# A new order of one pipeline pass of a graph and attention kernel: products, softmaxes and copies on three engines

**Profile.** One profiled execution on the slowest core, in us unless ns is written; L12 is line 12 of the kernel. 1 busy time (PEld: TensorE's weight loads), 2 busy tenths in 40 slices (PEclk: granted clock), 3 DMA queues, 4 the chain that ended last, 5 costly groups with the idle time before them and its releaser, 6 DMA issues.

```text
span 1147.7 us, 27154 instructions
## 1 busy us (share of the span) xinstructions
PE 1094.7 (95%) x9688; PEld 1017.5 (89%) x9688; DVE 908.8 (79%) x2735; ACT 888.4 (77%) x2733; POOL 387.0 (34%) x496
## 2 busy tenths in 40 slices
PE   5889999999999999999999999999999999999874
PEld 5778999999999999999999999999999999999863
DVE  2557788888888888888888888888888888888754
ACT  4457778888877887888778788877878887787664
POOL 1233244232333424233343323334333333432421
PEclk9999999999999999999999999999999999999987
DMA  8000000000000000000000000000000000000000
GB/s 268 20 19 20 20 2 29 29 29 29 28 27 3 24 27 27 27 27 27 11 16 27 27 27 27 27 20 8 27 27 27 27 27 27 0 18 20 10 11 28
DMA packets 27874, 32.34 MB, mean 28 GB/s; under 512 B 2694, under 2 KB 23434, under 8 KB 27578
## 3 DMA queue, kind: packets, MB, share of 16 engines
q1 hardware_dynamic: 27184, 31.47, 8.9%
q10 hardware_dynamic: 650, 0.34, 0.1%
HBM read 23.41 MB, written 8.39 MB: 28 GB/s over the span
## 4 chain that ended last, share of the span: by engine, by line
PE 91%; DVE 4%; ACT 2%; issue 1%; DMA 0%; POOL 0%; ACTq 0%; POOLq 0%; DVEq 0%
PE b L383 40%; PE d L383 15%; PE d L560 10%; PE d L534 5%; PE b L646 3%; PE d L436 3%; PE b L625 3%; PE b L523 2%; PE b L580 1%; PE b L599 1%; PE b L421 1%; PE b L424 1%; PE b L419 1%; PE b L487 1%; PE b L374 1%
## 5 line engine op out<-in xcount | busy, mean ns | idle before, releaser
L717 ACT ACTIVATE qk_p<-d,qk_max 128x128 f32<-128x128 f32 x512 | 179.3, 411 | 2.5 <-DVE qk_max L978 2.5
L879 POOL TENSOR_TENSOR h_res<-h_res,b_r 128x256 f32<-128x256 f32 x64 | 46.6, 748 | 304.2 <-ACT h_res L708 304.2
L383 PE MATMUL b<-wo_w_high,gat_gp_high 128*128 128x258 f32 x512 | 144.9, 283 | 2.5 <-DVE add_p L965 2.5
L856 POOL TENSOR_TENSOR vare<-mv,eps 128x2 f32<-128x2 f32 x96 | 62.2, 648 | 250.9 <-DVE mv L942 250.9
L383 PE MATMUL b<-wo_w_high,gat_gp_low 128*128 128x258 f32 x512 | 144.4, 282 | 0.0
L383 PE MATMUL b<-wo_w_low,gat_gp_high 128*128 128x258 f32 x512 | 144.1, 282 | 0.0
L727 ACT ACTIVATE wh<-d 128x1024 f32<-128x1024 f32 x64 | 65.6, 1025 | 93.2 <-PE d L383 93.2
L904 POOL TENSOR_TENSOR gat_gp_low<-gat_g,gat_gp_high 128x1024 fp32r<-128x1024 f32 x32 | 77.1, 2409 | 165.5 <-ACT gat_gp_high L803 165.5
L978 DVE CUSTOM_DVE_ANT_0 d<-d,mask 128x128 f32<-128x128 f32 x512 | 130.3, 328 | 2.0 <-issue 2.0
L560 PE MATMUL d<-add_pt,wh 128*128 128x128 f32 x1024 | 128.0, 278 | 3.2 <-ACT wh L727 3.2
L560 PEld LDWEIGHTS d<-add_pt,wh 128*128 128x128 f32 x1024 | 119.2, 192 | 10.6 <-issue 9.9
(11 more groups left out here) (182 smaller groups left out, 3576.6 us busy)
## 6 DMA issues: line engine op xcount, KB each, us to landing
x_in<-in_xT SPq DMA_DIRECT2D x32, 256.0 KB, 3.2
x_res<-in_x SPq DMA_DIRECT2D x32, 256.0 KB, 3.2
out_x<-out_s SPq DMA_DIRECT2D x32, 256.0 KB, 2.2
gat_g<-in_W_headsT SPq DMA_DIRECT2D x1, 1024.0 KB, 5.2
wh<-in_W_heads SPq DMA_DIRECT2D x2, 512.0 KB, 7.9
qk_p<-in_W_outT SPq DMA_DIRECT2D x1, 1024.0 KB, 11.1
shared<-in_W_out SPq DMA_DIRECT2D x1, 1024.0 KB, 13.5
qk_pt<-in_w SPq DMA_DIRECT2D x2, 256.0 KB, 9.0
```

Of the source, the lines that this page charges most:

```text
L383: mm = pe.matmul(dst, lhs[a][k], rhs[b][k], start=(k == 0 and i == 0), stop=(k == n - 1 and i == 2))
L717: a = act.activation(qk_p[:, r, ob, b, :], at(f"qk_scores_{half}")[:, j * P:(j + 1) * P], ACT.Exp, bias=mx[:, j:j + 1], scale=-1.0, accum_ ...
L856: pool.tensor_tensor(vare[:], var, eps[:], ALU.add).then_inc(vare_ready, 1)
L879: p = pool.tensor_tensor(h_res[:, b], h_res[:, b], b2_r[:], ALU.add)
```

**Timings so far.**

| what | value |
|---|---|
| median of 3 runs | 1150.6 us |
| profiled execution, its own time | 1149.9 us |
| its span in the profile | 1147.7 us |
| busy: TensorE / VectorE / ScalarE / GpSimd | 1094.7 / 908.8 / 888.4 / 387.0 us |
| one steady pass, 600.90 to 634.21 us | 33.31 us |
| busy in it: TensorE / VectorE / ScalarE / GpSimd | 33.31 / 28.03 / 27.36 / 11.70 us |
| TensorE busy from 0 to 100 us | 75.94 us |
| TensorE busy from 1066 to 1147 us | 53.72 us |

**Reference program.**

```python
def gat_heads(x, adj, W, a):                 # additive attention, 4 heads, then 1 head on their output
    Wh = einsum('bnf,hfo->bhno', x, W)
    e = leaky(f1(Wh, a)[..., None] + f2(Wh, a)[..., None, :])     # slope 0.01
    attn = softmax(where(adj > 0, e, -1e9), axis=-1)
    return einsum('bhnm,bhmo->bhno', attn, Wh)

def L0(x):
    h = elu(gat_heads(x, adj, W_heads, a_heads))                  # A
    out = elu(gat_heads(concat(h), adj, W_out, a_out))            # B
    y = relu(out @ w1 + b1) @ w2 + b2 + out                       # D
    return layernorm(y) * gamma + beta

def L1(h):                                                        # 8 heads of 32
    q, k, v = heads(h @ Wq.T + bq), heads(h @ Wk.T + bk), heads(h @ Wv.T + bv)
    attn = softmax(where(adj == 0, -inf, q @ k.T / sqrt(32)))     # C
    return (attn @ v) @ Wo.T + bo                                 # E

x = layernorm(x + L0(x)); x = layernorm(x + L1(x))
```

**Modification.** The order of the work of a pass changes on TensorE, ScalarE and VectorE. On TensorE the second wh product goes ahead of the transposes of the additive probabilities (p_t), and the product h_t moves from bank b7 to b6. On ScalarE the additive exponentials go from around the feed-forward activations to after the attention exponentials, the first attention exponentials go ahead of the copy of h_t, the second copy of wh goes ahead of the copies of p_t, and the rounding of the B output (gat2_high) goes from the end of a pass into the next one, between the two slopes. On VectorE the additive maxima, the second attention maxima, y2 and its statistics, the additive normalisation and gat2_low move accordingly. No operation is added or taken away.

```diff
-    ("ffn1", "b4", "D", "hid_high"), ("wh2_0", "b5", "B", "wh2_ready_0"), ("h_t", "b7", "D", "h_t_ready"),
+    ("ffn1", "b4", "D", "hid_high"), ("wh2_0", "b5", "B", "wh2_ready_0"), ("h_t", "b6", "D", "h_t_ready"),
...
                 if A:
                     wh_product(0)
+                    wh_product(1)
                     pe.wait_ge(dve_done["add_norm"], n_a)
                     for hp in range(HA // 2):
                         pe.wait_ge(*read(f"p_t_{hp}", it))
...
-                    wh_product(1)
...
+                if A:
+                    slope(0)
+                if D:
+                    act.wait_ge(dve_done["gat2_ready"], n_d)
+                    act.activation(gat2_gp[0][:], gat2_g, ACT.Copy).then_inc(act_done["gat2_high"], 1)
+                if A:
+                    slope(1)
...
-                if A:
-                    add_exp(0)
                 if D:
                     act.wait_ge(pe_done["ffn1_done"], n_d)
...
-                if A:
-                    add_exp(1)
+                if C:
+                    qk_exp(0)
                 if D:
                     act.wait_ge(pe_done["h_t_done"], n_d)
                     act.activation(h_res[:].rearrange("p b n -> p (b n)"), at("h_t")[:], ACT.Copy)\
                         .then_inc(act_done["h_t_ready"], 1)
-                if C:
-                    qk_exp(0)
+                if C:
                     qk_exp(1)
+                if A:
+                    add_exp(0)
+                    add_exp(1)
...
                 if A:
                     wh_copy(0)
+                    wh_copy(1)
                     for hp in range(HA // 2):
                         act.wait_ge(pe_done[f"p_t_done_{hp}"], n_a)
...
-                    wh_copy(1)
...
+                if A:
+                    leaky(0)
+                if D:
+                    dve.wait_ge(act_done["gat2_high"], n_d)
+                    dve.tensor_tensor(flat(gat2_gp[1][:], "k b n"), flat(gat2_g, "k b n"),
+                                      flat(gat2_gp[0][:], "k b n").bitcast(F32), ALU.subtract).then_inc(dve_done["gat2_low"], 1)
+                if A:
+                    leaky(1)
...
                 if C:
                     qk_minus_max(0)
+                    qk_minus_max(1)
...
+                if A:
+                    add_minus_max(0)
+                    add_minus_max(1)
...
+                if C:
+                    qk_sums(0)
+                    qk_normalise(0)
                 if A:
                     dve.wait_ge(act_done["add_exp_1"], n_a)
                     dve.reciprocal(add_rec[:], add_sum[:]).then_inc(dve_done["add_rec_ready"], 1)
```

More of the change, by code:

```diff
@@ L668, in body, with slope @@
                     act.wait_ge(prepared["b1_ready"], 1)
+                def slope(hp):
+                    act.wait_ge(pe_done[f"add_scores_done_{hp}"], n_a)
+                    act.activation(flat(add_p[:, 2 * hp:2 * hp + 2], "h b m"), at(f"add_scores_{hp}")[:], ACT.Copy,
+                                   scale=SLOPE).then_inc(act_done[f"slope_{hp}"], 1)
                 if A:
[L670 to L673, removed]
+                    slope(0)
[4 more added lines that the diff above has]
+                    slope(1)
                 if O:
@@ L690, in add_exp, with qk_exp @@
                     a.then_inc(act_done[f"add_exp_{hp}"], 1)
-                if A:
-                    add_exp(0)
+                def qk_exp(half):
+                    act.wait_ge(dve_done[f"qk_max_{half}"], n_c)
+                    mx = flat(qk_max[:, 2 * half:2 * half + 2], "r j")
+                    sums = flat(qk_sum[:, 2 * half:2 * half + 2], "r j")
+                    for j in range(2 * OB * G):
+                        r, ob, b = 2 * half + j // (OB * G), j // G % OB, j % G
+                        a = act.activation(qk_p[:, r, ob, b, :], at(f"qk_scores_{half}")[:, j * P:(j + 1) * P], ACT.Exp,
+                                           bias=mx[:, j:j + 1], scale=-1.0, accum_out=sums[:, j:j + 1])
+                    a.then_inc(act_done[f"qk_exp_{half}"], 1)
                 if D:
@@ L832, in body @@
                                    bias=-1.0).then_inc(act_done["gat2_exp"], 1)
-                if B:
-                    act.wait_ge(dve_done["gat2_ready"], n_b)
-                    act.activation(gat2_gp[0][:], gat2_g, ACT.Copy).then_inc(act_done["gat2_high"], 1)
             iterations(act, body)
@@ L960, in body, with leaky, add_minus_max @@
                     dve.wait_ge(prepared["b1_ready"], 1)
-                if A:
[L962 to L970, removed]
+                def leaky(hp):
+                    dve.wait_ge(act_done[f"slope_{hp}"], n_a)
+                    p2 = flat(add_p[:, 2 * hp:2 * hp + 2], "h b m")
+                    dve.tensor_tensor(p2, at(f"add_scores_{hp}")[:], p2, ALU.max)\
+                        .then_inc(dve_done[f"leaky_{hp}"], 1)
+                def add_minus_max(hp):
+                    dve.wait_ge(dve_done[f"leaky_{hp}"], n_a)
+                    dve.tensor_reduce(add_max[:, hp * HA // 2 * G:(hp + 1) * HA // 2 * G],
+                                      add_p[:, 2 * hp:2 * hp + 2].rearrange("p h b m -> p (h b) m"), AX, ALU.max,
+                                      negate=True).then_inc(dve_done[f"add_max_{hp}"], 1)
+                if A:
+                    leaky(0)
[5 more added lines that the diff above has]
+                    leaky(1)
                 def qk_minus_max(half):
@@ L997, in body @@
                                       ALU.subtract).then_inc(dve_done["gat_low_1"], 1)
-                if C:
-                    qk_minus_max(1)
                 if E:
-                    dve.wait_ge(dve_done["y2_ready"], n_e)
-                    row_stats(y2[:, g["E"].base % 2], stats2, dve_done["y2_stats"])
+                    par = g["E"].base % 2
+                    dve.wait_ge(pe_done["proj_done"], n_e)
+                    dve.wait_ge(pool_done["x1b_ready"], n_e)
+                    dve.tensor_tensor(y2[:, par], at("proj")[:].rearrange("p (b n) -> p b n", b=G), x1b[:, par],
+                                      ALU.add).then_inc(dve_done["y2_ready"], 1)
+                if A:
+                    add_minus_max(0)
+                    add_minus_max(1)
                 def qk_sums(half):
@@ L1023, in body @@
                     dve.wait_ge(dve_done["y_stats"], n_d)
[L1024 to L1033, removed]
+                if E:
+                    dve.wait_ge(dve_done["y2_ready"], n_e)
+                    row_stats(y2[:, g["E"].base % 2], stats2, dve_done["y2_stats"])
                 def wh2_values(b):
@@ L1037, in wh2_values @@
                         .then_inc(dve_done[f"wh2_ready_{b}"], 1)
+                if D:
+                    mean_variance(mv, stats, dve_done["y_mv"])
                 if B:
@@ L1043, in body @@
                     qk_normalise(0)
+                if A:
+                    dve.wait_ge(act_done["add_exp_1"], n_a)
+                    dve.reciprocal(add_rec[:], add_sum[:]).then_inc(dve_done["add_rec_ready"], 1)
+                    dve.wait_ge(dve_done["add_rec_ready"], n_a)
+                    p3 = add_p[:].rearrange("p h b m -> p (h b) m")
+                    dve.tensor_tensor(p3, p3, add_rec[:].unsqueeze(2).broadcast_to([P, HA * G, P]), ALU.mult)\
+                        .then_inc(dve_done["add_norm"], 1)
                 if D:
@@ L1140, in body @@
                                              in1=at("gat2")[:], op0=ALU.min, op1=ALU.max).then_inc(dve_done["gat2_ready"], 1)
-                    dve.wait_ge(act_done["gat2_high"], n_b)
-                    dve.tensor_tensor(flat(gat2_gp[1][:], "k b n"), flat(gat2_g, "k b n"),
-                                      flat(gat2_gp[0][:], "k b n").bitcast(F32), ALU.subtract).then_inc(dve_done["gat2_low"], 1)
             iterations(dve, body)
```

**Predicted.** The prediction took TensorE to bound the steady passes, 33.31 us busy in a pass of 33.31 us. Its terms were 1150.6 + 9.3 (wait at v) - 3.5 (filling and draining) = 1156.4 us, between 1148 and 1162 us.

**After the run.** The kernel now needs 1.2% more time.

The kernel got slower: 1163.59 us median (1162.59 to 1164.99, 4 runs) against 1150.08 us (1148.5 to 1152.31, 4 runs) of the kernel before in the same series. The ratio is 1.0117, with a 95% interval of 1.0095 to 1.0139. The profiled execution has a span of 1160.7 us against 1147.7 us, so the 13.0 us between the two traces is the difference to be explained.

What follows compares the result with a forecast made beforehand.

Steps and rivals of the forecast that it cites:

- a new wait at the product v: At v on TensorE: it may write bank b6 only after ScalarE has copied the second additive probability half out.
- about 0.3 us late in every pass, about +9 us: At v on TensorE: ScalarE's 2.00 us of copies against 1.75 us of work, v about 0.3 us late in 29 passes.
- the cover: On TensorE between wh_1 and v: additive transposes, 0.88 us, and first attention transposes, 0.87 us, 1.75 us in all.
- the draining gives back 2 to 3 us: In the draining: first attention exponentials no longer stand behind the copy of h_t, giving back 2 to 3 us.
- the filling gains some 1 us: While the pipeline fills: the earlier wh_1 gives back some 1 us.
- The slack: Other moves fit: additive normalisation near 17.5 us, wanted at 18.9 us; additive maxima, y2, h_t bank changes 0.6 us or more.

**Why the prediction failed on the size of the slowdown.**

The prediction was 1156.4 us, between 1148 and 1162 us, slower with a chance of 0.76. The direction was right, and so was the main mechanism, a new wait at the product v in every pass. The measured 1163.59 us is above the range. In the traces the full passes cost 12.85 us where 9.3 us was forecast, the draining cost 4.7 us where 2.5 us was to be gained, and the filling gained 4.5 us where 1 us was forecast. The first two errors are +3.5 and +7.2 us, the third is -3.5 us; together they are the 7.2 us of the miss. The step that failed most is the draining: its sign was wrong.

**The cause, forecast and shown.** The product v writes the PSUM bank that the second half of the additive probabilities is read from. With the second wh product put ahead of their transposes, ScalarE has to copy wh (0.92 us until its next copy starts) and both halves (1.08 us) while TensorE has 1.75 us of work. The trace has v idle for 0.34 us behind that copy, 29 times; the terms of the forecast make 0.33 us (29 times this would be 9.6 us, and the sum has 9.3 us). Moving only the copies of the probabilities ahead of the copy of wh gave 1152.0 us, and moving only v to another bank gave 1150.1 us, both with steady passes of 33.3 us instead of 33.77 us, against 33.31 us before the change. The kernel before with only the second wh product and its copy moved took 1164.1 us. So this one wait, with what it causes, is the main cause: +12.85 us over 29 passes in the traces.

**The step "about 0.3 us late in every pass, about +9 us" was too small.** It took the cover to last until the end of the attention transposes, and so counted the idle time alone. But before the change v did not start at that end: it started 0.79 us after the first of them, about 0.25 us before the end that the trace gives for the last. After the change it starts 1.39 us after the first. So v is 0.60 us late, 0.34 us as idle time and 0.26 us as lost overlap; in the chain of waits the second part looks like longer matmuls (1.68 instead of 1.41 us for v), but from v's first start to the next product they take 1.49 us before and 1.51 us after. Against this the new order on VectorE removed a stall of about 0.14 us a pass that the kernel before had ahead of the second feed-forward product; the prediction did not know of it. Together 0.60 - 0.14 = 0.46 us, measured 0.44 us a pass.

The two remedies leave a remainder of the same kind. With the copies ahead of the copy of wh, and with v in another bank, v starts 0.90 us after the transposes, 0.05 us behind the copy that it needs: still 0.11 us late, with no idle time beside it. The removed stall pays for that, and the pass comes out at 33.3 us.

The trace shows weight loads running ahead of matmuls: in the kernel after, the load for the second product of a group starts at 611.69 us, while the first product (611.61 us, 0.37 us) runs, and its own product at 611.81 us. By the Trainium skill, page "TensorE: Matmul & The Clock Gate", section "Architectural detail: the array is 16× 32×32, not 1× 128×128", TensorE's queue can pull a weight load ahead of running matmuls; the trace agrees. At v a wait stands in front of both: the load and the first product start together there, at 623.84 and 623.85 us, and both without overlap with the transposes. Before the change the load led by only 0.03 us (621.21 and 621.24 us), so what is lost is mainly the overlap with the transposes, not the lead of the load.

**The step "the draining gives back 2 to 3 us" had the wrong sign.** The two draining passes with stage D and without A got 4.3 us longer, and the draining as a whole 4.7 us. The attention exponentials did start earlier, but the copy of h_t went behind them, GpSimd's 1.44 us of bias addition behind that, and y on VectorE behind that; y waited 2.01 and 3.11 us, where it had waited for nothing before, and the normalisation of the exponentials stands behind y in VectorE's stream. With the copy of h_t put back in these two passes alone, they took 55.65 instead of 58.46 us; with the second attention maxima also put back there, and v in another bank, 54.66 us, against 54.16 us before the change. I had followed the exponentials to the transposes and left out that VectorE comes to them through y. In pass 33 this is seen plainly: the first eight exponentials were done by about 1084.5 us, and their normalisation started at 1089.56 us. By the Trainium skill, page "PSUM — Partial Sum Buffer", section "Engine vs sequencer instructions", the queues of ScalarE, VectorE and GpSimd are strictly first in, first out; the trace agrees.

**The step "the filling gains some 1 us" was too small, the right way.** The filling was 4.5 us shorter in the profiled pair (98.39 instead of 102.90 us). But code that is the same up to there took from 98.39 to 103.57 us in four single executions, and of the kernel before there is one trace only, so the size of this gain is not shown. In the traces the two ends together gave +0.2 us, where -3.5 us was forecast.

**The slack was read rightly.** The additive exponentials, 5 us and more later in the pass, and their normalisation made TensorE wait in no steady pass; in the steady pass the chain has no VectorE piece. The normalisation ended 0.8 us before the transposes that need it started (620.76 and 621.59 us), where 1.4 us was forecast. With v in another bank, and with the copy of h_t and the second attention maxima put back to their old places in the draining, the kernel took 1147.85 us, ratio 0.9991 (0.9978 to 1.0004) to before: the new order brings next to nothing in the steady passes, which TensorE fills at 33.33 us either way. What its filling may gain is within 0.2% of the time, which can't be told from none here.

**What to carry to other kernels.**

When a pass is full of one engine's work, price an order change by the reuse of each buffer: the work between a buffer's last write and its next write must cover all that the reading engine has queued ahead of that read. If it falls short by 0.3 us, the copy or the bank is a one-line remedy, and the cost is the idle time plus the overlap that the late product had with the products ahead of it (0.34 and 0.26 us here). Look at filling and draining passes by themselves, and follow every in-order queue through the operations between, not only the chain of data.

**What was not expected of the hardware.**

A late operand of a product need not show as idle time of TensorE: in the steady passes of the kernel before, the weight load ahead of the second feed-forward product started at 609.57 us, 0.12 us after VectorE's 609.45 us, and TensorE's row has no idle time beside it. It showed only as 36 matmuls taking 4.46 us in the chain, against 4.29 us where the operand was early, and as a first product that starts 0.52 us after the transposes ahead of it (609.08 and 609.60 us) instead of 0.36 us. The same holds for v with the copies put first: 0.90 us instead of 0.79 us, and no idle time.

The filling differs from one execution to the next: over the kernel after and three of its variants, which have the same code up to there, but for the bank of v, which these passes don't use, the scores of pass 4 started at 98.39, 99.97, 100.03 and 103.57 us; in the last one the granted clock was 0.93 over the first 100 us (0.74 from 60 to 80 us), against 0.98 in those at 98.39 and 100.03 us. A lower clock there fits the longest filling, but no run tests it, and the other differences stay open.
